# Last half round of attention finished inside the edge part's programs

### Which function is being tuned?

```python
# layer 0
qkv = x projected by wq, wk, wv
dw = conv5x5_depthwise(qkv); pw = grouped_1x1(dw)
f = concat([qkv, pw]).reshape(B, -1, 3 * d, N)
query, key_, value = relu(f[:, :, :d]), relu(f[:, :, d:2 * d]), f[:, :, 2 * d:]
value_pad = concat([value, ones])
scores = einsum('bhdn,bhen->bhde', value_pad, key_)
out = einsum('bhde,bhen->bhdn', scores, query)
out = out[:, :, :-1] / (out[:, :, -1:] + EPS)
x2 = conv1x1(out, proj_kernel) * inv + (bn_beta - bn_mean * inv) + x
# layer 1
E = stack([sobel, |laplacian|, diagonal, gradient])(x2)
feat = gelu(batchnorm(einsum('kbchw,koc->kbohw', E, w_branch)))
ef = feat * sigmoid(gelu(mean(feat) @ w_att1.T) @ w_att2.T)
out = gelu(layernorm(w_fuse @ ef)) + x2
```

### What was edited?

The tail of the last convolved half moves from `final` into functions that `attention` hands to `edges`. TensorE's part (`scores_rest`) runs at the start of the edge block, ahead of the first projection, and ends in a wait until VectorE has read both banks. VectorE's `invert` and `mixed_weights` run first in its start; the eight divisions run in steps 1 and 2, four in each, behind the residual of the chunk before. SyncE first issues the loads of image 0's mixed weights and first chunk, the vectors and two chunks of the residual, then writes and reads back the inverse, writes the mixed weights and loads the constants; the spills follow the x2 write in steps 1 and 2. Semaphores of the attention part now live to the end of the program, and the buffers that the tail uses come first in the memory layout, under `feat`, which is first written after them.

```diff
@@ -52,42 +52,22 @@
        "b_att2", "b_fuse", "ln_gamma", "ln_beta"]
 
 
-def attention(nc, banks, io, dram):
-
+def attention(nc, banks, io, dram, kept):
+
+    rest = {}
     with ExitStack() as ctx:
         def sb(name, shape):
 
         def sem(name):
+            return kept.enter_context(nc.semaphore(name))
 
         QUADS = 4
         QD = P // QUADS
         QH = QD // HD
         XR, LR, TB, LATE, LT, OR = 2, 4, 4, 4, 2, 4
 
-
...
@@ -367,19 +368,27 @@
 
                 def final(it):
                     conv(it, True, True)
+
+                def invert_rest():
+                    it = IT - 1
                     write_inverse(it, 1)
-                    write_w(it, 1)
                     sp.wait_ge(den_written, 16 * START + 32 * it + 32)
                     for i in range(OR):
                         load_inverse(it, 1, i)
-                    for j in range(NCH):
+                    write_w(it, 1)
+
+                def spill_rest(js):
+                    for j in js:
                         if j + OR < NCH:
-                            load_inverse(it, 1, j + OR)
-                        spill(it, 1, j)
+                            load_inverse(IT - 1, 1, j + OR)
+                        spill(IT - 1, 1, j)
+
+                def all_spilled():
                     for s in out_written:
                         sp.wait_ge(s, 16 * START + 32 * at(IT, 0, 0) // OR)
                     sp.wait_ge(w_out_written, 16 * START + 64 * IT)
 
+                rest["sp"] = invert_rest, spill_rest, all_spilled
                 pairs(sp, first, steady, final)
 
             @block.tensor
@@ -531,9 +540,16 @@
 
                 def final(it):
                     conv(it)
+
+                def scores_rest():
+                    it = IT - 1
                     denominate(it, 1)
                     turn_scores(it, 1)
                     mix_weights(it, 1)
+                    pe.wait_ge(den_evac, START + 2 * it + 2)
+                    pe.wait_ge(w_out_ready, START + 2 * it + 2)
+
+                rest["pe"] = scores_rest
 
                 pairs(pe, first, steady, final)
 
@@ -634,9 +650,20 @@
 
                 def final(it):
                     conv(it, True, True)
-                    scores_to_mix(it, 1)
-                    for j in range(NCH):
-                        round_out(it, 1, j)
+
+                def turn_rest():
+                    scores_to_mix(IT - 1, 1)
+
+                def round_rest(js):
+                    for j in js:
+                        round_out(IT - 1, 1, j)
+
+                def all_spilled():
+                    for s in out_written:
+                        act.wait_ge(s, 16 * START + 32 * at(IT, 0, 0) // OR)
+                    act.wait_ge(w_out_written, 16 * START + 64 * IT)
+
+                rest["act"] = turn_rest, round_rest, all_spilled
 
                 pairs(act, first, steady, final)
 
@@ -797,11 +824,17 @@
 
                 def final(it):
                     conv(it, True, False)
-                    invert(it, 1)
-                    mixed_weights(it, 1)
-                    for j in range(NCH):
-                        divide(it, 1, j)
-                        split_out(it, 1, j)
+
+                def invert_rest():
+                    invert(IT - 1, 1)
+                    mixed_weights(IT - 1, 1)
+
+                def divide_rest(js):
+                    for j in js:
+                        divide(IT - 1, 1, j)
+                        split_out(IT - 1, 1, j)
+
+                rest["dve"] = invert_rest, divide_rest
 
                 pairs(dve, first, steady, final)
 
@@ -857,8 +890,10 @@
 
                 pairs(pool, first, steady, final)
 
-
-def edges(nc, banks, io, dram, out):
+    return rest
+
+
+def edges(nc, banks, io, dram, out, rest):
 
     with ExitStack() as ctx:
         def sb(name, shape):
@@ -979,6 +1014,8 @@
 
             return NCH * b + j
 
+        FIRST, SECOND = range(NCH // 2), range(NCH // 2, NCH)
+
         def schedule(start, step, drain, fusion):
 
 
@@ -1030,6 +1067,8 @@
                     for to, source in ((w_att1[:, :, :].rearrange("p k o -> p (k o)"), io["att1T"]), (w_att2[:, :], io["att2T"])):
                         sp.dma_start(to, source).then_inc(gate_w_loaded, 16)
 
+                invert_rest, spill_rest, all_spilled = rest["sp"]
+
                 def start():
                     for s in stored:
                         sp.sem_inc(s, 16 * START)
@@ -1037,6 +1076,10 @@
                         load_mixed(0, i)
                         load_att(0, 0, i)
                     sp.dma_start(vec[:, :, :].rearrange("p v m -> p (v m)"), io["vec"]).then_inc(vec_loaded, 16)
+                    for j in range(2):
+                        load_x(0, j, j)
+                    invert_rest()
+                    load_constants()
 
                 def load_constants():
                     for dst, src in ((w_branch[:, :, :, :].rearrange("p k e o -> p (k e o)"), io["branchT"]),
@@ -1085,9 +1128,8 @@
                     if pj is not None:
                         if mj is None and pj[1] >= 2:
                             sp.wait_ge(x2_written, 16 * (chunk(*pj) - 1))
-                        load_x(*pj, slot)
-                        if mj is None and prev_p is None:
-                            load_constants()
+                        if mj is not None or pj[1] >= 2:
+                            load_x(*pj, slot)
                         if prev_p is not None:
                             sp.wait_ge(projected, KT * chunk(*pj))
                             if isinstance(pj[1], int) and pj[1] == 0:
@@ -1095,6 +1137,8 @@
                             load_att(*pj, 1)
                     if prev_p is not None:
                         write_x2(*prev_p, 1 if slot is None else 1 - slot)
+                    if mj is None and pj[1] >= 1:
+                        spill_rest(FIRST if pj[1] == 1 else SECOND)
                     if fresh:
                         load_gate_weights(mj[0])
 
@@ -1109,6 +1153,8 @@
                         load_rows(p, 0, 0, 16 * chunk(p, LAG))
                         for k in range(1, KT):
                             load_rows(p, 0, k)
+                        if b is None:
+                            all_spilled()
 
                 def load_out(b, j):
                     sp.dma_start(x_out[:, j % 2, :, :],
@@ -1139,6 +1185,7 @@
                 def start():
                     for s in (branched, fused, var_ready):
                         pe.sem_inc(s, START)
+                    rest["pe"]()
 
                 def bias_mean():
                     pe.wait_ge(ready, 2)
@@ -1249,11 +1296,15 @@
 
             @block.scalar
             def _(act):
+                turn_rest, round_rest, all_spilled = rest["act"]
+
                 def start():
                     for s in [done["edges"], feat_ready, std_ready]:
                         act.sem_inc(s, START)
+                    turn_rest()
                     act.wait_ge(set_up, 1)
                     nc.scalar.activation(root[:, :], v("bn0_var"), ACT.Sqrt, bias=eps[:, 3:4]).then_inc(rooted, 1)
+                    round_rest(FIRST)
 
                 def diagonal(n, s):
                     act.wait_ge(done["diag"], n)
@@ -1302,7 +1353,9 @@
                 def drain(p, b):
                     if b is None:
                         act.wait_ge(scaled, 3)
+                        round_rest(SECOND)
                         act.wait_ge(ready, 5)
+                        all_spilled()
                     else:
                         roots(KT * chunk(b, NCH), (KT - 1) % 2)
                         features(b, NCH - 1)
@@ -1362,7 +1415,10 @@
 
             @block.vector
             def _(dve):
+                invert_rest, divide_rest = rest["dve"]
+
                 def start():
+                    invert_rest()
                     for s in [rstd_ready, squares_added] + xb_used:
                         dve.sem_inc(s, START)
                     dve.sem_inc(normed, NORMED)
@@ -1463,6 +1519,8 @@
                             stencils(*mj, k, k >= 1 or prev_m is not None)
                         if k == 0 and prev_p is not None:
                             add_residual(*prev_p, 1 if slot is None else 1 - slot, (2, 3))
+                            if mj is None:
+                                divide_rest(FIRST if pj[1] == 1 else SECOND)
                     if pj is not None:
                         add_residual(*pj, slot, (0, 1))
 
@@ -1563,8 +1621,8 @@
     }
     with ExitStack() as ctx:
         banks = [ctx.enter_context(nc.psum_tensor(f"bank{i}", [P, CH], F32)) for i in range(8)]
-        attention(nc, banks, io, dram)
-        edges(nc, banks, io, dram, out)
+        rest = attention(nc, banks, io, dram, ctx)
+        edges(nc, banks, io, dram, out, rest)
 
 
 def kernel(x, L0_conv_wq, L0_conv_wk, L0_conv_wv, L0_conv_dw_kernel, L0_conv_pw_kernel, L0_conv_proj_kernel,
```

(24 more changed lines are left out.)

### What did one profiled run look like?

How to read it: one execution, slowest core, us unless ns; L and a number is a source line. 1 busy time by engine, 2 the same in 40 slices (tenths; PEclk the granted TensorE clock), 3 DMA queues, 4 the chain that set the end, 5 groups by cost and what they waited for, 6 DMA issues and landing times. The chain is left out here.

```text
span 4727.8 us, 82817 instructions
## 1 busy us (share of the span) xinstructions
PE 4394.5 (93%) x30440; PEld 3543.8 (75%) x30440; DVE 2851.6 (60%) x4120; ACT 2212.0 (47%) x3983; POOL 1244.8 (26%) x1030
## 2 busy tenths in 40 slices
PE   8999999999999999999999999589989999999968
PEld 6887888888878878878888888466666676666626
DVE  4354454354454454544544544289789978978996
ACT  3343343343343433433433433056576666666666
POOL 2442432433433424424324333000030020002003
PEclk9999999999999999999999999799999999999989
DMA  6685685686776766856866767767456746746613
GB/s 195 222 290 200 234 289 203 240 274 214 245 241 222 265 226 235 285 199 234 288 205 225 265 218 236 267 213 246 163 197 216 248 145 209 253 158 203 204 54 126
DMA packets 486710, 1046.33 MB, mean 221 GB/s; under 512 B 40624, under 2 KB 94512, under 8 KB 484016
## 3 DMA queue, kind: packets, MB, share of 16 engines
q1 hardware_dynamic: 486320, 1040.99, 65.4%
HBM read 665.02 MB, written 375.82 MB: 220 GB/s over the span
## 5 line engine op out<-in xcount | busy, mean ns | idle before, releaser
L825 POOL TENSOR_TENSOR toeplitz<-taps 128x512 f32<-128x512 f32 x768 | 900.7, 1201 | 882.8 <-PE bank L488 804.0
L488 PEld LDWEIGHTS bank<-toeplitz,columns 128*128 128x128 f32 x8192 | 960.4, 193 | 15.1
L488 PE MATMUL bank<-toeplitz,columns 128*128 128x128 f32 x8192 | 960.1, 276 | 0.0
L394 PE MATMUL bank<-x_hi,w_hi 128*128 128x512 f32 x1536 | 619.0, 403 | 19.8 <-DVE x_lo L672 19.2
L396 PE MATMUL bank<-x_lo,w_hi 128*128 128x512 f32 x1536 | 603.9, 393 | 0.0
L395 PE MATMUL bank<-x_hi,w_lo 128*128 128x512 f32 x1536 | 603.9, 393 | 0.0
L1548 POOL TENSOR_TENSOR centred<-centred,x_out 128x512 f32<-128x512 f32 x128 | 174.4, 1384 | 1606.5 <-ACT centred L1331 1604.8
L759 DVE TENSOR_SCALAR ckey_t<-bank 128x256 f32<-128x256 f32 x256 | 108.6, 424 | 776.3 <-PE bank L488 776.3
L1181 PE MATMUL bank<-edge,w_branch 128*128 128x512 f32 x1024 | 485.8, 624 | 76.2 <-ACT edge L1279 76.2
L478 PE MATMUL bank<-loaded,toeplitz 128*128 128x256 f32 x2048 | 505.5, 391 | 53.6 <-DMA loaded<-tiles_dram 45.2
L672 DVE TENSOR_TENSOR x_lo<-x_sb,x_hi 128x1536 fp32r<-128x1536 f32 x128 | 251.8, 1967 | 426.6 <-ACT x_hi L543 426.6
(11 more groups left out here) (143 smaller groups left out, 6836.1 us busy)
## 6 DMA issues: line engine op xcount, KB each, us to landing
x_sb<-in_x_tiled SPq DMA_DIRECT2D x128, 1024.0 KB, 6.2
loaded<-tiles_dram SPq DMA_DIRECT2D x256, 433.5 KB, 5.8
tiles_dram<-tiles SPq DMA_DIRECT2D x112, 867.0 KB, 7.3
inverse<-inverse_dram SPq DMA_DIRECT2D x256, 256.0 KB, 7.9
att_dram<-out_hi SPq DMA_DIRECT2D x256, 256.0 KB, 4.4
att_dram<-out_lo SPq DMA_DIRECT2D x256, 256.0 KB, 5.7
att_hi<-att_dram SPq DMA_DIRECT2D x64, 1024.0 KB, 7.6
att_lo<-att_dram SPq DMA_DIRECT2D x64, 1024.0 KB, 10.0
```

Source lines behind the costliest of these rows:

```text
L394: nc.tensor.matmul(banks[t][:, :], wh, xh, start=(k == 0), stop=False)
L488: last = nc.tensor.matmul(bank[:, v * M:(v + 1) * M], columns[:, h % 2, t - T_K, v + b, a * HT:(a + TO) * HT], w[:, t, d, :], start=(d == ...
L825: last = nc.gpsimd.tensor_tensor(toeplitz[:, h % 2, t, :].rearrange("p (d o r) -> p d o r", o=HD, r=PL), tap, point, ALU.mult)
```

### What were the times without the change?

| | us |
|---|---|
| median of 3 runs (4719.28 to 4723.08) | 4719.41 |
| profiled execution | 4729.61 |
| its span | 4727.8 |
| PE busy | 4394.5 (93%) |
| DVE busy | 2851.6 (60%) |
| ACT busy | 2212.0 (47%) |
| granted TensorE clock, mean over the span | 0.967 |

### Did it help?

About level: a run takes 0.29% less time than it did.

| | before | changed |
|---|---|---|
| median us (12 runs each, side by side) | 4723.99 (4718.28 to 4731.3) | 4710.97 (4701.57 to 4722.66) |
| ratio to before | 1 | 0.9971, 95% interval 0.9962 to 0.9981 |
| profiled execution, span us | 4727.8 | 4703.7 |

The account below looks back on a forecast made before the run. The prediction took TensorE to set the time nearly everywhere, its start in the edge part held by a semaphore behind the inverse's write. 16.5 - 3 + 1 = 14.5 us gained gave 4705 us, range 4696 to 4713.

Parts of the forecast that it names:

- head start: Turn from attention to edges: edge loads can start near 2959.7, 36 us sooner, with their data there at 2976.6.
- the gain there: First projection: TensorE, held by the residual semaphore's start value, starts near 2996, 16.5 us sooner.
- The spills' price: Beside the projections: 4 MB of spills and half of 2 MB of inverses on the queue; late chunks cost 3 us.
- The divisions themselves: VectorE in the edge part: divisions of about 10 us a half fit between residuals.
- The return: Edge part: 1 us comes back from the stall of constants.
- The sum: Whole change: 16.5 us earlier start, less 3 for late chunks, plus 1 back, makes 14.5 us gained.
- The way it named to the other side: Spills delay each next chunk and the x2 write for their full 18 us, 1.5 more than gained; time 4721 us.
- the rest of the 18 us: Queue beside the projections: idle stretches and an earlier load of residual and constants absorb most of 18 us of transfers.

### Why was the prediction right?

**The main cause.** All times here that count from the last masking are taken in the traces from the start of the last score masking on VectorE. Before, TensorE stood 49.3 us between attention and the edge part, because the edge part's first loads were issued only when the last spill had landed. The change lets them start 36.6 us sooner (1.2 instead of 37.8 us after the last masking), and TensorE starts the first projection 17.8 us sooner (36.9 instead of 54.7). The first stencil comes 12.8 us sooner (128.4 instead of 141.2), and the kernel's time is 0.9971 of what it was (0.9962 to 0.9981), 13.7 us less. With the tail alone put back into attention, layout and load order kept, the first stencil was back at 140.5 us: the moved tail is the cause of the stage's gain. That kernel's whole time, 0.999 of before (0.9975 to 1.0005), agrees but is too uncertain to show it by itself.

**Only half of the head start arrives.** The prediction said that TensorE could not use the data when they land, as VectorE gives the residual semaphore its start value behind the mixed weights, which wait for the inverse's write, which SyncE issues behind 10.6 MB of loads. It put the gain there at 16.5 us; 17.8 was measured, as the loads began 1.2 us after the masking instead of 1.9, and the first projection 35.7 us after them instead of 36.3. In the changed kernel the inverse was ready near 2957.8 us, its write was issued at 2971.6 and landed 11.7 us later; VectorE had idled 24.97 us for it, and 1.9 us after that the first projection ran. With the start value given before that wait, and nothing else changed, the first projection began at 18.6 us, and its wait was ended by the data. So the wait was the semaphore's. With the inverse's write and read-back put ahead of all loads, the write landed in 2.0 us and the first projection started at 31.9 us, sooner than in the change although the loads started 13.8 us later. The Trainium skill, in "DMA: Bandwidth & Descriptors", section "Queues, rings and completion order", says that each DMA engine consumes the descriptors of a ring in order; the 11.7 us behind the loads against 2.0 us without them agree.

**The spills' price.** The prediction took 3 us for chunks delayed by the spills' bytes. The mechanism came, at more than twice that size: the third chunk took 28.9 us from residual to residual instead of 22.2, 6.8 us more. TensorE waited 4.7 us for its first half, and with spills of 32 columns instead of 512, issued at the same points of the program, that wait was 1.1 us and the chunk took 23.2 us. Beside the 4.7 us of waiting some 2 us of the 6.8 are clock (an estimate from eleven matmuls that start about 0.43 us apart instead of 0.23): in the changed kernel the granted clock was 0.67 over 3030 to 3040 us, the stretch with the wait, between two levels that other windows show whole, 0.50 (1.2 GHz) while TensorE stood and 1.00 (2.4 GHz) while it ran without a gap. The Trainium skill names the same two levels in "TensorE: Matmul & The Clock Gate", section "What's actually happening". The divisions themselves cost TensorE nothing to be seen: they ran on VectorE in 9.6 us a half (3009.7 to 3019.3 and 3031.5 to 3041.1), in time for the next residuals at 3022.7 and 3051.6.

**The return.** It predicted 1 us back where the constants had delayed the second chunk. Before, TensorE waited 1.8 us there; in the changed kernel this wait is gone, and the second chunk takes 21.8 us instead of 23.9, 2.1 less. The constants are now issued while TensorE projects the first chunk, 9 us ahead of the second chunk's load (2989.0 and 2998.1 us); that this is what took the wait away was not tested alone.

**The sum.** 17.8 us sooner at the first projection and 0.1 in the first chunk, 2.1 back in the second, less 6.8 in the third and 0.4 from its last residual to the first stencil: 12.8 us. The prediction had 16.5 + 1 - 3 = 14.5. Its terms were off by 1.3, 1.1 and 3.8 us, the first two to the side that made up for the third, so that the sum is closer than its parts: that much is luck. The measured median of 4710.97 us lies in the range of 4696 to 4713, 2 us below its upper end and 6.0 above the predicted 4705. Of these 6.0 us, 4.6 come from the base: the sum was taken off 4719.4 us, and the kernel before has a median of 4723.99 in 12 runs. The way it named to the other side, 18 us of spilled bytes in full on the path, did not come: the third chunk lost 6.8 us. The queue had little room beside the spills, with a DMA share of 0.98 to 1.06 from 3010 to 3050 us, and more ahead of them, 0.61 from 2990 to 3000 us; what took up the rest of the 18 us was not tested.

**What stayed on the table.** Giving the start value first freed 18.3 us at the first projection but only 7.8 at the first stencil, since SyncE itself stood behind the inverse and issued the second chunk's load 41.8 us after the masking; TensorE waited 13.6 us for it. With the inverse's write and read-back ahead of the loads instead, the first stencil came 6.2 us sooner than in the change. Here a wait in the program of the engine that issues the transfers was paid by the loads behind it: in the trace with the start value first, SyncE issued none from 2971.5 to 2981.1 us. Both cures at once were not tried.

### What carries over to other kernels?

When work is moved beside the next stage, look for the semaphore that the next stage's first instruction waits on, and for what stands ahead of its increment in that engine's program: here a start value that depended on nothing stood behind a round trip through DRAM, and half of a head start of 36.6 us went there. Put a short transfer that others wait for ahead of the bulk on the same queue; with 10.6 MB of loads issued ahead of it, it took 25.5 us from ready to landed (2957.8 to 2983.3), alone 2.0. Where single runs differ by more than the effect, measure the stage in the traces from an event that both kernels share, and say what lies ahead of that event.

### What did the runs show that was not expected?

A 256 KB write's time from issue to landing grew only from 2.0 to 11.7 us behind the loads, and that is less than half of its delay. SyncE was held at issue: two loads of the residual took it 5.22 us to issue and the last of the attention loads 3.35 us, where an issue on an idle queue took 0.32 to 0.5. So 13.8 us, from the inverse ready to the write's issue, went in getting onto the queue, and they do not show in the transfer's own landing time.

The start of the last masking, with the operations of the rounds ahead of it unchanged, lay between 2945.6 and 2957.8 us in the five traces without extra work, a drift as large as the effect. It does not build up evenly. Followed from masking to masking, the changed kernel's trace is 6.4 us behind that of before at one of them (934.87 against 928.51 us), 1.2 ahead much later (2402.54 against 2403.69), and 9.5 ahead at the last. So most of the 9.5 us arose in the last 554 us of attention. Over that stretch all five kernels with the new memory layout gained on the one trace of before, by 0.1 us (spills of 32 columns) to 8.3 (the change). The kernel with the tail put back has a median 5.8 us below that of before, inside its noise, where the traces from the last masking on differ by 0.4. Whether the layout has a part in this is open; it would take several traces of each kernel.
